# A sixteen-slot attention pipeline: eight whole-bank units in place of sixteen half-bank ones, and ScalarE's casts in one piece

## What was changed

The units of q, k, v and wo become two per kind and batch, each over the whole bank (q and k: 512 tokens in one matmul instruction per half of the features; v and wo: two token tiles). They take other slots and positions. VectorE, not ScalarE, copies the transposed quantised rows `xqT`, in one instruction, and that unit moves from C to E. Both `ffn` units stand at A. In ScalarE's slot, both halves of the casts follow the second exponential (before, one half followed the second and one the third), and q and k units at A are emptied at the slot's end. Helpers for a loop that was not in use are replaced by plain ones, with the same waits.

```diff
 UNITS = (
     [("xT", 0, -24, A), ("xT", 1, -24, E)]
-    + [("q", n, -21 + n // 2, (A, E)[n % 2]) for n in range(4)]
-    + [("k", n, -19 + n, E) for n in range(4)]
-    + [("v", n, -12 + n, E) for n in range(3)] + [("v", 3, -9, A)]
+    + [("q", n, -21 + n, E) for n in range(2)]
+    + [("k", n, -18 + n, A) for n in range(2)]
+    + [("v", 0, -12, E), ("v", 1, -10, A)]
     + [("maxT", g, 4 * g - 3, A) for g in range(QUADS)]
-    + [("wo", n, *at) for n, at in enumerate(((33, E), (34, E), (35, A), (35, E)))]
-    + [("xqT", 0, 41, C)]
-    + [("ffn", 0, 42, A), ("ffn", 1, 42, E)]
+    + [("wo", n, 34 + n, A) for n in range(2)]
+    + [("xqT", 0, 41, E)]
+    + [("ffn", n, 42 + n, A) for n in range(2)]
 )
...
 # ScalarE
-                    half, tokens = n // 2, slice(n % 2 * T // 2, (n % 2 + 1) * T // 2)
-                    nc.scalar.activation(qk[:, half, which, tokens], shared[:, 0:T // 2], ACT.Identity,
-                                         bias=bqk[:, half, which:which + 1]).then_inc(shared_free, 1)
+                    nc.scalar.activation(qk[:, n, which, :], shared[:, :], ACT.Identity,
+                                         bias=bqk[:, n, which:which + 1]).then_inc(shared_free, 1)
...
-                exp(s, r, 1)
-                unit(s, r, A)
-                take_parts(s, r, 0)
-                exp(s, r, 2)
-                unit(s, r, C)
-                take_parts(s, r, 1)
-                exp(s, r, 3)
-                rest_of_xqT(s, r)
-                unit(s, r, E)
+                exp(s, 1)
+                unit(s, A, ("xT", "maxT"))
+                take_parts(s, 0)
+                take_parts(s, 1)
+                exp(s, 2)
+                exp(s, 3)
+                unit(s, A, ("q", "k"))
+                unit(s, E, ("xT", "q"))
...
 # VectorE
-                    nc.vector.tensor_tensor(
-                        v_ones[:, parity(b), n, :, 0:HD], shared[:, 0:D].rearrange("p (h d) -> p h d", d=HD),
-                        bv_all[:, :].rearrange("p (h d) -> p h d", d=HD), ALU.add).then_inc(shared_free, 1)
+                    for u in range(2):
+                        last = nc.vector.tensor_tensor(
+                            v_ones[:, b % 2, 2 * n + u, :, 0:HD],
+                            shared[:, u * D:(u + 1) * D].rearrange("p (h d) -> p h d", d=HD),
+                            bv_all[:, :].rearrange("p (h d) -> p h d", d=HD), ALU.add)
+                    last.then_inc(shared_free, 1)
...
-                    part = residual(b)[:, n, :]
-                    nc.vector.tensor_tensor(part, shared[:, 0:D], part, ALU.add).then_inc(shared_free, 1)
+                    part = residual(b)[:, 2 * n:2 * n + 2, :].rearrange("p n d -> p (n d)")
+                    nc.vector.tensor_tensor(part, shared[:, :], part, ALU.add).then_inc(shared_free, 1)
+                elif name == "xqT":
+                    nc.vector.tensor_copy(xqT[:, :, :], shared[:, :].bitcast(BF16).rearrange("p (k t) -> p k t", k=KT)).then_inc(shared_free, 1)
...
 # TensorE
-                    half, tokens = n // 2, slice(n % 2 * T // 2, (n % 2 + 1) * T // 2)
                     for k in range(KT):
-                        last = nc.tensor.matmul(shared[:, 0:T // 2], w[:, k, half, :], xnT[:, k, tokens],
+                        last = nc.tensor.matmul(shared[:, :], w[:, k, n, :], xnT[:, k, :],
                                                 start=(k == 0), stop=(k == KT - 1))
...
-                    for u, t in enumerate((2 * n, 2 * n + 1) if name == "ffn" else (n,)):
+                    for u in range(2):
+                        t = 2 * n + u
```

More of the change, by code:

```diff
@@ L95, in place @@
     return 16 * b + offset
[L98 to L123, removed]
@@ L126, in at_batch @@
[L126 to L149, removed]
@@ L152, in wait_all, with unit_table @@
[L152 to L174, removed]
+def unit_table():
+    table = {}
+    for b in range(B):
+        for name, n, offset, pos in UNITS:
+            assert (place(b, offset), pos) not in table
+            table[place(b, offset), pos] = name, n, b
+    return table
@@ L177, in quad_step, with filled, batch_at, wait @@
+UNIT_AT = unit_table()
+ORDER = {UNIT_AT[key]: count for count, key in enumerate(sorted(UNIT_AT))}
+def filled(name, n, b):
+    return ORDER[name, n, b] + 1 if b >= 0 else 0
+def batch_at(slot, offset):
+    return next((b for b in range(B) if place(b, offset) == slot), None)
+def wait(eng, sem, value):
+    if value > 0:
+        eng.wait_ge(sem, value)
 def quad_step(slot):
@@ L370, in slot @@
                     for which, stack in enumerate((q_stack, k_stack)):
[L371 removed]
+                        b = batch_at(s, STACK[part][which])
                         if b is None:
@@ L416, in slot @@
                     sp.dma_start(target, ffn_rows(b)[:, :, :]).then_inc(stored, 16)
-            slots(sp, slot)
+            for s in range(FIRST, END):
+                slot(s)
             sp.wait_ge(stored, 16 * B)
@@ L446, in normalise, with slot @@
                 last.then_inc(done, 1)
-            def slot(s, r):
-                if r is None and s == BIAS_SLOT:
+            def slot(s):
+                if s == BIAS_SLOT:
                     pool.wait_ge(bias_loaded, BIASES)
@@ L452, in slot @@
                     for which in range(2):
-                        b = batch_at(s, r, REST[n][which])
+                        b = batch_at(s, REST[n][which])
                         if b is not None:
-                            wait(pool, rounded, b, lambda c: 4 * c + 2 * n + which + 1)
+                            wait(pool, rounded, 4 * b + 2 * n + which + 1)
                             whole = qk[:, :, which, :]
@@ L498, in slot @@
                     nc.gpsimd.tensor_tensor(rope[:, which, 2, :], first, sin_sb[:, :], ALU.mult)
-                    wait(pool, shared_free, b, filled(name, 3))
+                    wait(pool, shared_free, filled(name, 1, b))
                     nc.gpsimd.tensor_tensor(rope[:, which, 1, :], second, sin_sb[:, :], ALU.mult)
                     nc.gpsimd.tensor_tensor(second, second, cos_sb[:, :], ALU.mult).then_inc(rope_products, 1)
-                    wait(pool, rope_products, b, lambda c: 2 * c + which + 1)
+                    wait(pool, rope_products, 2 * b + which + 1)
                     nc.gpsimd.tensor_tensor(first, rope[:, which, 0, :], rope[:, which, 1, :], ALU.subtract)
                     nc.gpsimd.tensor_tensor(second, rope[:, which, 2, :], second, ALU.add).then_inc(rope_done, 1)
-            slots(pool, slot)
+            for s in range(FIRST, END):
+                slot(s)
         @block.scalar
@@ L527, in _, with unit @@
             nc.scalar.activation(table_scratch, neg_half[:, :], ACT.Exp)
-            def unit(s, r, pos):
-                found = unit_at(s, r, pos)
-                if found is None or found[0] not in ("xT", "q", "k", "maxT", "xqT"):
+            def unit(s, pos, names):
+                found = UNIT_AT.get((s, pos))
+                if found is None or found[0] not in names:
                     return
                 name, n, b = found
-                wait(act, shared_full, b, filled(name, n))
+                wait(act, shared_full, filled(name, n, b))
                 if name == "xT":
@@ L577, in take_parts @@
                         if half == 0 and n == 0:
-                            wait(act, rope_done, b, lambda c: 2 * c + which + 1)
+                            wait(act, rope_done, 2 * b + which + 1)
                         elif half == 0:
-                            wait(act, rest_done, b, lambda c: 4 * c + which + 1)
+                            wait(act, rest_done, 4 * b + which + 1)
                         last = nc.scalar.copy(parts[:, which, n, half], qk[:, half, which, :])
@@ L583, in take_parts, with slot @@
                             last.then_inc(rounded, 1)
-            def slot(s, r):
-                if r is None and s == BIAS_SLOT:
+            def slot(s):
+                if s == BIAS_SLOT:
                     act.wait_ge(bias_loaded, BIASES)
-                exp(s, r, 0)
+                exp(s, 0)
                 for g in range(QUADS):
-                    b = batch_at(s, r, 4 * g + 8)
+                    b = batch_at(s, 4 * g + 8)
                     if b is not None:
-                        wait(act, pv_done, b, lambda c: 4 * c + g + 1)
-                        wait(act, y_gathered, b, lambda c: 16 * 5 * (2 * c + g // 2))
+                        wait(act, pv_done, 4 * b + g + 1)
+                        wait(act, y_gathered, 16 * 5 * (2 * b + g // 2))
                         nc.scalar.copy(y_quad[:, g % 2, :], y_acc[:, :]).then_inc(y_moved, 1)
-                exp(s, r, 1)
-                unit(s, r, A)
-                take_parts(s, r, 0)
-                exp(s, r, 2)
-                unit(s, r, C)
-                take_parts(s, r, 1)
-                exp(s, r, 3)
-                rest_of_xqT(s, r)
-                unit(s, r, E)
-            slots(act, slot)
```

(114 more changed lines are left out.)

185 lines of the change are left out of this document (88 added, 97 removed).

## What the kernel has to compute

```python
xn = layernorm(x)                                   # x: (16, 512, 256) f32
q, k, v = (split_heads(xn @ w + b) for w, b in ...) # 16 heads of 16
q, k = rope(q, k)
attn = softmax(einsum('bhqd,bhkd->bhqk', q, k) * 16 ** -0.5)
x = x + einsum('bhqk,bhkd->bhqd', attn, v).merge_heads() @ wo + bo
f = layernorm(x)
s = max(abs(f), axis=2) / 127;  r = max(abs(rhs), axis=0) / 127
x = x + (int8(round(f / s)) @ int8(round(rhs / r))) * s * r
```

## Where the time went without the edit

| what | value |
| --- | --- |
| time, median of 3 | 1165.26 us (1162.59 to 1165.58) |
| profiled execution's own time | 1165.82 us, span 1163.8 us |
| TensorE (PE) busy | 1057.3 us, 91% of the span |
| VectorE (DVE) busy | 837.5 us, 72% |
| ScalarE (ACT) busy | 765.7 us, 66% |
| GpSimd (POOL) busy | 633.7 us, 54% |
| chain that ended last | PE 76%, DVE 11%, ACT 5% |
| mean granted TensorE clock | 0.975 |

### Profiler output for the unedited kernel

One profiled execution on the slowest core, in us unless ns is written; L12 is line 12 of the kernel. 1 busy time (PEld: TensorE's weight loads), 2 busy tenths in 40 slices (PEclk: granted clock), 3 DMA queues, 4 the chain that ended last, 5 costly groups with the idle time before them and its releaser, 6 DMA issues.

```text
span 1163.8 us, 16530 instructions
## 1 busy us (share of the span) xinstructions
PE 1057.3 (91%) x5578; PEld 446.4 (38%) x5578; DVE 837.5 (72%) x1143; ACT 765.7 (66%) x1474; POOL 633.7 (54%) x681
## 2 busy tenths in 40 slices
PE   4488999999999999999999999999999999999732
PEld 2242434444444444444344444444444444423211
DVE  2457677877878787887878777778878787788332
ACT  1216787767777777767777777777677777777600
POOL 3726262757567564657576575646575665521243
PEclk9998999999999999999999999999999999999965
DMA  3302124232334333342424343332424242320220
GB/s 110 103 24 95 34 83 102 68 99 66 114 71 128 75 107 89 89 111 54 110 57 124 74 125 79 101 93 77 93 71 117 60 129 57 115 70 21 57 64 18
DMA packets 95381, 97.09 MB, mean 83 GB/s; under 512 B 15554, under 2 KB 90946, under 8 KB 95298
## 3 DMA queue, kind: packets, MB, share of 16 engines
q1 hardware_dynamic: 93346, 94.47, 29.7%
q10 hardware_dynamic: 1952, 1.58, 0.5%
HBM read 27.27 MB, written 8.91 MB: 31 GB/s over the span
## 4 chain that ended last, share of the span: by engine, by line
PE 76%; DVE 11%; ACT 5%; issue 4%; POOL 2%; DMA 1%; POOLq 0%; SPq 0%; ACTq 0%; DVEq 0%
PE y_acc L897 19%; PE scoresT L864 17%; PE scores L879 15%; PE shared L850 13%; PE shared L841 10%; DVE rowmax L697 5%; ACT probs L567 4%; DVE f_amax L762 1%; DVE f L679 1%; PE shared L824 1%; PE shared L834 1%; ACT xqT L551 1%; DVE y_recip L750 1%; PE shared L828 1%; DMA yT<-recips 0%
## 5 line engine op out<-in xcount | busy, mean ns | idle before, releaser
L697 DVE TENSOR_REDUCE rowmax<-scores 128x2 f32<-128x1024 f32 x512 | 618.6, 1219 | 146.5 <-PE scores L879 144.6
L567 ACT ACTIVATE probs<-scoresT 128x512 f32<-128x512 f32 x1024 | 597.9, 601 | 171.2 <-PE scoresT L864 157.8
L864 PE MATMUL scoresT<-q_stack,k_stack 98*128 98x512 bf16 x1024 | 387.7, 383 | 18.6 <-ACT probs L567 14.4
L879 PE MATMUL scores<-k_stack,q_stack 96*128 96x512 bf16 x1024 | 308.6, 383 | 2.9 <-DVE rowmax L697 2.7
L897 PE MATMUL y_acc<-probs,v_ones 128*17 128x512 f32 x2048 | 270.3, 600 | 1.7 <-ACT y_quad L596 1.7
L864 PEld LDWEIGHTS scoresT<-q_stack,k_stack 98*128 98x128 bf16 x1024 | 97.7, 97 | 238.1 <-ACT probs L567 171.9
L879 PEld LDWEIGHTS scores<-k_stack,q_stack 96*128 96x128 bf16 x1024 | 100.7, 99 | 100.3 <-DVE rowmax L697 7.7
L543 ACT ACTIVATE qk<-shared,bqk 128x256 f32<-128x256 f32 x128 | 61.0, 477 | 73.6 <-PE shared L841 73.6
L497 POOL TENSOR_TENSOR parts<-qk,cos_sb 128x512 f32<-128x512 f32 x32 | 47.9, 1496 | 97.4 <-ACT qk L543 97.4
L459 POOL TENSOR_TENSOR parts<-qk,parts 128x1024 bf16<-128x1024 f32 x32 | 68.2, 2132 | 52.5 <-ACT parts L581 52.5
L500 POOL TENSOR_TENSOR parts<-qk,sin_sb 128x512 f32<-128x512 f32 x32 | 41.0, 1281 | 102.4 <-ACT qk L543 102.4
(11 more groups left out here) (80 smaller groups left out, 900.7 us busy)
## 6 DMA issues: line engine op xcount, KB each, us to landing
q_stack<-parts SPq DMA_DIRECT2D x192, 128.0 KB
k_stack<-parts SPq DMA_DIRECT2D x192, 128.0 KB
xn<-in_L_attn_x_dram SPq DMA_DIRECT2D x17, 512.0 KB, 8.0
y_raw<-y_quad SPq DMA_DIRECT2D x128, 64.0 KB
yT<-recips SPq DMA_DIRECT2D x32, 256.0 KB
x<-in_L_attn_x_dram SPq DMA_DIRECT2D x15, 512.0 KB, 4.2
out_dram<-f SPq DMA_DIRECT2D x15, 512.0 KB, 5.2
q_stack<-maxparts SPq DMA_DIRECT2D x128, 4.0 KB, 1.7
```

Of the source, the lines that this page charges most:

```text
L567: nc.scalar.activation(probs[:, h % 8, kt, :], scoresT[kt % 2][:, :], ACT.Exp, scale=SCALE).then_inc(exp_done, 1)
L697: nc.vector.tensor_reduce(rowmax[:, g % 2, col:col + 2], scores[pair][:, :, :], AX.X, ALU.max).then_inc(rowmax_done, 1)
L864: nc.tensor.matmul(scoresT[kt % 2][:, :], k_stack[:, parity(b), h, kt * P:(kt + 1) * P], q_stack[:, parity(b), h, :], start=True, stop=Tru ...
L879: last = nc.tensor.matmul(scores[pair][:, u, :], q_stack[0:ROWS, parity(b), h, qt * P:(qt + 1) * P], k_stack[0:ROWS, parity(b), h, :], sta ...
```

## Measured

Slower: a run takes 1.0% more time than it did.

The changed kernel takes 1175.67 us (median of 4, 1173.32 to 1180.63), the kernel before 1164.99 us beside it: a ratio of 1.0101, 95% interval 1.0064 to 1.0138. The forecast was 1192 us.

The account below looks back on a forecast made before the run. TensorE was taken to bound the steady state; gaps losing 2.8 to 3.5 us less 1.2 us from xqT, times 16 batches, gave 26 to 37 us more, less a little: 1192 us, 8 in 10 between 1175 and 1206.

Parts of the forecast that it names:

- Which gaps are bare: TensorE's waits for the exponential that no unit covers: thirteen per batch after (ten slot ends, three middles) against three before.
- What a bare gap costs: At each slot end or middle without a unit, the next transposed scores start late, losing 0.28 to 0.35 us.
- What xqT gives back: Waits around xqT at C and before the second ffn unit: place E and VectorE's copy save about 1.2 us per batch.
- The net per batch: Steady batch: 2.8 to 3.5 us lost at uncovered gaps, about 1.2 us regained at xqT, so 1.6 to 2.3 us longer.
- ScalarE's casts in one piece: ScalarE's casts in the slot: beside large units at A in most slots, they were said to cost nothing.
- 26 to 37 us, less a little for fewer hand-overs: Whole kernel: net 1.6 to 2.3 us times 16 batches, less an unsized little for fewer hand-overs and small bubbles.
- The strongest way to the other side: Bare slot ends absorbed by exponentials running ahead after a large unit; only xqT's 1.2 us per batch remains, 1147 us; faster 0.12.

## Afterwards

### Why the direction was right and the size wrong

**The main cause of the loss.** Every steady batch of the changed kernel takes 66.81 us instead of 64.49 us, since TensorE waits more often for the exponential two before its next transposed scores: fourteen such gaps lose 4.04 us per batch, where three lost 0.84 us. With k, the second v and the wo units moved from the middle of the slots to their ends, still whole-bank, the batch took 64.96 us and the kernel 1150.73 us instead of 1175.67 us. So 1.85 us per batch hang on where these five units stand: about 1.4 us of it are gaps covered again, and about 0.5 us are small holes before units behind the products with v, which the kernel before has too. **What hid most of the loss** is a faster head and tail: 32.1 us were lost from the third row-maxima transpose to the last, and 18.0 us before that and 6.3 us behind it were won. By an estimate below, most of the win of the first batch came with TensorE's rate.

**Which gaps are bare: right but for one.** The prediction counted ten bare slot ends and three bare middles after the change, against three gaps before. The trace of the changed kernel shows all thirteen, and a fourteenth that was not counted: the end of slot 0, which loses 0.20 us at the second key tile of slot 1.

**What a bare gap costs: right in sum, wrong in detail.** It was put at 0.28 to 0.35 us each. Seven ends lose 0.21 us and three 0.28 us; the middles of slots 0 and 12 lose 0.76 and 0.56 us (the starts are 0.98 and 0.78 us apart, and 0.22 us would do), since ScalarE empties a whole-bank k or q unit, 0.68 us, just before the exponential that is waited for. With 0.21 us in the middle of slot 4 and the 0.20 us at slot 0 that makes 4.04 us, against 0.84 us for the three gaps before (0.35, 0.21 and 0.28 us): 3.2 us more per batch, within the forecast 2.8 to 3.5 us. That it came out in this range was luck in part: most gaps were cheaper than forecast, and the queueing in ScalarE, which the forecast left out, made up for it.

**What xqT gives back: mis-sized.** The prediction took 1.2 us per batch, from two waits around the unit and one before the second ffn unit. With xqT's move to the slot's end and VectorE's copy alone, the kernel before got 0.70 us per batch faster, and took 1154.36 instead of 1165.70 us. A wait of 0.27 us before the unit stays, and so does the 0.26 us before the second ffn unit, which in the changed kernel stands before the q unit behind it.

**The net per batch: 1.6 to 2.3 us forecast, 2.32 us measured.** The move of the five units gives +1.85 us and xqT −0.70 us. By subtraction, the kernel with all its large units at slot ends (64.96 us) against the one with half-bank units and xqT moved (63.79 us), 1.17 us are left for the merging itself. No run changed only that. The starts in these two traces account for it: nine gaps lose 2.63 us in the first and three lose 0.84 us in the second, and about 0.6 us go the other way in small holes around the half-bank units. Sixteen units cover more ends than eight. ScalarE's casts in one piece cost nothing in the kernel before, as the prediction said of the change: alone they gave 1166.32 us and a batch of 64.49 us.

**The step that failed: "26 to 37 us, less a little for fewer hand-overs".** The sum multiplied the net by 16 batches and treated the kernel as steady state throughout. From the third to the last row-maxima transpose 32.1 us were lost, not 16 × 2.32 = 37.1 us, as the first and the last batch of that stretch lost only 1.0 and 0.5 us. And "a little" was 24.3 us: 18.0 us up to the third row-maxima transpose and 6.3 us behind the last.

In the first batch nothing covers a unit: TensorE computes, ScalarE or VectorE empties the one shared bank, and TensorE waits. The first row-maxima transpose came at 68.73 us instead of 82.55 us. With q, k and v of the first batch alone cut into halves again, it came at 81.77 us and the kernel took 1188.75 us: 13.1 us more, and 23.0 us above the kernel before. So 13.0 of the 13.8 us come from merging the units of that one batch. They are mostly not the saved hand-overs. With half-bank units in the head TensorE ran at half its rate, 2.08 us for the matmuls that take 1.03 us in steady state, and with whole ones it came back to the full rate behind the first, 1.98 us. By an estimate from these rows, worked out in the last section, about 4 of the 13.0 us are fewer hand-overs and about 9 us are the rate. The prediction had no term for TensorE's rate at all.

From the first to the third such transpose 4.2 us more are won, 3.2 us of them between the second and the third, where the kernel before took 17.72 us at a mean granted clock of 0.81 and the changed one 14.48 us at 1.00 (columns: stretch, length, busy time and instructions of PE, PEld, DVE, ACT and POOL, granted clock, DMA share, GB/s):

```profile
94.36:112.08 17.72, 14.24 (x54) 4.11 (x54) 11.21 (x11) 12.71 (x25) 14.90 (x12) 0.81 0.41 136
79.59:94.07 14.48, 11.97 (x57) 4.38 (x57) 11.02 (x12) 12.45 (x24) 11.63 (x10) 1.00 0.40 130
```

With the first batch in halves the third was still 5.0 us ahead of the kernel before, so this part does not come from the first batch's units. Behind the last transpose, the four half-bank wo units of the last batch took 10.0 us (1130.38 to 1140.41 us), and the two whole ones 6.7 us (1142.22 to 1148.91 us), the second of them at the full rate:

```profile
1130.38 2.05 PE L850 MATMUL shared<-wo_sb,yT 128*128 128x256 f32 x4 [4.56 <-DVE yT L755]
...
1138.33 2.08 PE L850 MATMUL shared<-wo_sb,yT 128*128 128x256 f32 x4 [0.52 <-DVE xn L676]
```

```profile
1142.22 3.75 PE L755 MATMUL shared<-wo_sb,yT 128*128 128x256 f32 x8 [4.93 <-DVE yT L660]
1146.92 1.99 PE L755 MATMUL shared<-wo_sb,yT 128*128 128x256 f32 x8 [0.95 <-DVE xn L580]
```

What makes up the other 3 us of the tail, and what kept the clock up in the stretch before the third transpose, was not separated.

**The sum as measured, on the profiled spans.** −18.0 us up to the third row-maxima transpose, +29.2 us over the next thirteen batches (861.80 against 832.57 us), +2.8 us to the last transpose, −6.3 us behind it: +7.7 us. The timed medians differ by 10.7 us, as the four executions of the changed kernel lie between 1173.32 and 1180.63 us and the profiled one is the shortest of them.

**The strongest way to the other side** had the exponentials run ahead after a large unit, so that bare slot ends would cost nothing. (Its 1.2 us for 16 batches would make 1146 us, not 1147.) They do not run ahead: only two banks hold transposed scores, and the pairs across bare ends start 0.43 to 0.50 us apart.

### What to carry to other kernels

In a software pipeline with a two-bank hand-over, filler work is worth most where it covers the hand-over's latency; list the gaps it covers before and after, as merging two fillers into one uncovers a gap even if the work is equal. Look at what the emptying engine has queued just before the instruction that is waited for, since a larger unit also makes a larger copy there. And price head and tail apart from the steady state: a chain that costs nothing once the pipeline is full is paid in full for the first batch, the matrix engine may run at another rate there, and what is saved there reaches the end.

### What the runs showed of the hardware

In the head, four float32 matmul instructions of 256 columns took 2.05 to 2.08 us, while the same four took 1.03 us in steady state: TensorE ran there at half its rate. The column of the granted clock reads 1.00 for that stretch of the kernel before:

```profile
13.00:38.00 25.00, 18.90 (x41) 10.98 (x42) 1.78 (x8) 5.99 (x12) 10.05 (x9) 1.00 0.13 41
```

In the tail of the same kernel the same shape took 2.05 to 2.08 us too, with waits of 0.52 to 0.71 us between, and there the column reads 0.50, the lower of the two levels (1.2 of 2.4 GHz):

```profile
1130.00:1140.50 10.50, 8.27 (x16) 4.71 (x16) 2.33 (x7) 0.00 (x0) 0.00 (x0) 0.50 0.15 50
```

So in the head the level is read from the durations, and the column does not show it there. All eight q and k units of the first batch ran so, each 2.05 to 2.08 us of work and then 0.56 to 0.63 us of waiting. The changed kernel's first whole-bank unit took 3.49 us, and from the second on they took 1.98 or 1.99 us, the full rate, though TensorE waited 0.84 us between:

```profile
16.84 3.49 PE L745 MATMUL shared<-xnT,wq_sb 128*128 128x512 f32 x4 [0.77 <-ACT xnT L449]
21.18 1.99 PE L745 MATMUL shared<-xnT,wq_sb 128*128 128x512 f32 x4 [0.84 <-ACT qk L454]
```

Its two v units show both levels with the granted clock beside them, 3.78 us at 0.50 and 1.99 us at 1.00:

```profile
46.80 3.78 PE L755 MATMUL shared<-wv_sb,xnT 128*128 128x256 f32 x8 [0.52 <-DVE rhs_scale L550]
51.49 1.99 PE L755 MATMUL shared<-wv_sb,xnT 128*128 128x256 f32 x8 [0.92 <-DVE v_ones L571]
```

```profile
46.80:50.60 3.80, 3.78 (x8) 2.52 (x8) 0.00 (x0) 0.00 (x0) 2.38 (x5) 0.50 0.54 185
51.40:53.50 2.10, 1.99 (x8) 1.44 (x8) 0.04 (x1) 0.00 (x0) 0.00 (x0) 1.00 0.25 86
```

So a unit of twice the columns took less time than a half-bank one, 1.98 against 2.08 us. Eight half-bank units of q and k took 21.1 us with their waits (8 × 2.64), the four whole ones 12.6 us (4.34 for the first, 3 × 2.76 for the others). At the lower level, with 3.78 us of work each and the same waits, the four would have taken 18.3 us, an estimate from these rows; by it 2.8 us of the 8.5 came from fewer hand-overs and 5.7 us from the rate. The v units took 10.4 us in halves (55.32 to 65.76 us) and 7.5 us whole (46.80 to 54.34 us); with 3.78 us for the second whole one too it would have been 9.3 us, so 1.1 us came from fewer hand-overs and 1.8 us from the rate. From there to the first row-maxima transpose the units are the same in both kernels, and the rest of the 13.0 us, 1.6 us, lies in a stretch where matmuls of the same shape took longer, as four row scores did, 1.91 us against 1.03 us. That makes the 4 and the 9 us. With the first batch in halves again, its units were back at 2.08 us: in this head the size of the units decided the level. The Trainium skill, "TensorE: Matmul & The Clock Gate", section "What's actually happening", says that the array runs at 1.2 GHz by default and at 2.4 GHz once it has been busy. These rows agree in both rates, and in them the half-bank units, with a wait behind each, stayed at the lower rate to the last.
